# Expert tiles: TensorE issues the two down products between and behind the gate and up products, in front of the transposes

## The chip, the cores and the metric

The kernel runs on one core of a Trainium2 chip. The metric is the device time of one execution in microseconds (us). Three runs of the kernel before took 1197.05, 1183.87 and 1189.6 us; their median is 1189.6 us. One more execution was recorded by the hardware profiler and took 1199.32 us.

## The reference

Eight sequences of 512 positions with 128 features pass through six residual steps: a mixture of experts, rotary attention with 16 heads, the same mixture of experts again, a low-rank feed-forward, causal attention, and the feed-forward again. The change lies in the mixture of experts, which is computed twice:

```
logits = xt @ router_w.T
topk_vals, topk_idx = jax.lax.top_k(logits, TOP_K)
...
for e in range(E):
    ge = jnp.sum(jnp.where(topk_idx == e, g, jnp.zeros_like(g)), axis=-1)
    h = jax.nn.silu(xt @ w_gate[e]) * (xt @ w_up[e])
    out = out + ge[:, None] * (h @ w_down[e])
```

There are 8 experts, each token goes to 2 of them, the hidden width is 256, and all is float32.

## The kernel before, in words

Tokens are sorted by expert in memory, and `expert_stage` works through them in 72 tiles of 128 rows (`TILES`: 64 for two copies of 4096 tokens, and one more for each expert). It runs twice, as `moe_a` and as `moe_b`, and nothing else runs on TensorE (PE) meanwhile. Each tile goes through these steps, with the names that the profile shows:

- SyncE loads the tile `x` (L1779). PE transposes it into `xt_ps` (L1833). ScalarE (ACT) rounds it to `hi` (L1867), and VectorE (DVE) takes the rest as `lo` (L1885).
- PE computes gate and up side by side, 512 columns wide, as three products into `up_ps`: `hi` with the rounded weights (L1816), `lo` with the rounded weights (L1817), `hi` with the rest of the weights (L1818). Here they are called first, second and third up product.
- ACT computes the silu of the gate half (L1856), DVE multiplies it with the up half to `h` (L1879).
- PE transposes the two halves of `h` into `ht_ps` (L1827), ACT copies them to `ht` (L1863). PE multiplies each half with the expert's down weights, two down products that add up in `y_ps` (L1841). `ht` is the stationary operand, the one that a weight load (LDWEIGHTS, engine PEld in the profile) brings into the array. Each of these float32 products is two weight loads and two matmuls in the trace, so a tile has four of each.
- DVE copies `y_ps` to `y` (L1896), and GpSimd (POOL) scatters its rows to memory (L1794).

Every engine has its own program, and semaphores join them. The order on an engine is written by hand in a function `iteration(t)`; `t.after(k)` is the tile k places later. So in the turn of tile t, PE works on tile t (up products), tile t-1 (transposes of `h`), tile t+2 (transpose of `x`) and tile t-2 (down products). `skewed` writes turns -2 to 7 and the last ones straight out, and puts turns 8 to 63 in a loop of 7 trips with 8 turns each. `expert` is read into a register by a load (L1822), and the operand's address is worked out by register steps, which the order of instructions shows as ISA or REGISTER_ALU; waits that stand in front of them are theirs.

Around the change, PE waits for `lo_done` before the up products, for `h_done` before the transposes of `h`, for `x_loaded` before that of `x`, and for `ht_copied` (of ACT, L1863) and `y_copied` (of DVE, L1896) before the down products. Buffers `up_ps`, `ht_ps`, `ht`, `y_ps`, `hi` and `lo` are double; `x`, `place` and `y` are eightfold.

Of the kernel before, what the change touches and what calls it, by code (L numbers as in the profile page):

```python
# [126 lines left out]
def skewed(engine, iteration, lead, lag=0, n=B, ways=2):  # L127

    first, last = max((lag + ways - 1) // ways, 1), (n - lead) // ways
    for t in range(-lead, ways * first):
        iteration(Unit(t // ways, t % ways, n, ways))
    with engine.Fori(first, last) as pair:
        for k in range(ways):
            iteration(Unit(pair, k, n, ways))
    for t in range(ways * last, n + lag):
        iteration(Unit(t // ways, t % ways, n, ways))
# [1153 lines left out]
E = 8  # L1292
# [450 lines left out]
def expert_stage(nc, name, const, w, r, slots, beside):  # L1743
# [3 lines left out]
    with ExitStack() as ctx:  # L1747
# [9 lines left out]
        ht = [sb(f"ht{k}", [P, 2, P]) for k in range(2)]  # L1757
# [4 lines left out]
        y_ps = [ps(f"y_ps{k}", [P, D]) for k in range(2)]  # L1762
# [3 lines left out]
        xt_done, hi_done, lo_done, up_done, silu_done, h_done, ht_done, ht_copied, y_done, y_copied = [  # L1766
            sem(n) for n in ("xt_done", "hi_done", "lo_done", "up_done", "silu_done", "h_done", "ht_done",
                             "ht_copied", "y_done", "y_copied")]

        with nc.Block(no_gpsimd_drain=True) as block:  # L1770
            @block.sync
            def _(sp):
                def iteration(t):
                    if at := t.after(AHEAD):

                        if t.after(AHEAD - WAYS):
                            sp.wait_ge(place_done, t.u + AHEAD - WAYS + 1)
                        row = sp.value_load(r["start"][0:1, bass.ds(at.u, 1)], min_val=0, max_val=X_ROWS - P)
                        sp.dma_start(x[at.par][:], slots["x"][bass.ds(row, P), :]).then_inc(x_loaded[at.par], 16)  # L1779

                skewed(sp, iteration, lead=AHEAD, n=TILES, ways=WAYS)
# [21 lines left out]
            @block.tensor  # L1803
            def _(pe):
                expert_of = [pe.alloc_register(f"{name}_expert{k}") for k in range(WAYS)]

                def iteration(t):
                    if at := t.after(0):
                        expert = pe.snap(expert_of[at.par], min_val=0, max_val=E - 1)
                        pe.wait_ge(lo_done, at.u + 1)  # L1810
                        if t.after(-2):

                            pe.wait_ge(h_done, at.u - 1)
                        k = at.par % 2
                        one = bass.ds(expert, 1)
                        nc.tensor.matmul(up_ps[k][:], hi[k][:], w["hi"][:, one, :], start=True, stop=False)  # L1816
                        nc.tensor.matmul(up_ps[k][:], lo[k][:], w["hi"][:, one, :], start=False, stop=False)  # L1817
                        nc.tensor.matmul(up_ps[k][:], hi[k][:], w["lo"][:, one, :], start=False,  # L1818
                                         stop=True).then_inc(up_done, 1)
                    if at := t.after(1):  # L1820

                        pe.reg_load(expert_of[at.par], r["expert"][0:1, bass.ds(at.u, 1)])  # L1822
                    if at := t.after(-1):

                        pe.wait_ge(h_done, at.u + 1)
                        for c in range(2):
                            last = nc.tensor.transpose(ht_ps[at.par % 2][:, c, :], h[at.par % 2][:, c, :],  # L1827
                                                       const["ident"][:])
                        last.then_inc(ht_done, 1)
                    if at := t.after(2):  # L1830
                        pe.wait_ge(x_loaded[at.par], 16 * (at.pair + 1))

                        nc.tensor.transpose(xt_ps[at.par % 2][:], x[at.par][:, 0:D], const["ident"][:]).then_inc(xt_done, 1)  # L1833
                    if at := t.after(-2):
                        expert = pe.snap(expert_of[at.par], min_val=0, max_val=E - 1)
                        pe.wait_ge(ht_copied, at.u + 1)
                        if at.after(-2):

                            pe.wait_ge(y_copied, at.u - 1)
                        for c in range(2):  # L1840
                            last = nc.tensor.matmul(y_ps[at.par % 2][:], ht[at.par % 2][:, c, :],  # L1841
                                                    w["down"][:, bass.ds(expert * 2 + c, 1), :],
                                                    start=(c == 0), stop=(c == 1))
                        last.then_inc(y_done, 1)

                skewed(pe, iteration, lead=2, lag=2, n=TILES, ways=WAYS)

            @block.scalar
# [200 lines left out]
```

## Time and profile before

| | |
|---|---|
| runs, median | 1189.6 us |
| profiled execution, its own time | 1199.32 us |
| span of that execution, first to last instruction | 1197.5 us |
| stage a, up products of the first to the last tile | 124.1 to 232.7 us |
| stage b, the same | 839.9 to 948.4 us |
| PE busy in 120 to 240 us | 112.13 of 120 us |
| ACT busy there | 60.50 us |
| DVE busy there | 75.27 us |
| POOL busy there | 69.26 us |
| granted TensorE clock there | 1.00 |

The profiled execution is 0.8% above the median of the runs. A busy time is the time in which an instruction of that engine was in work, and the granted clock is a share of 2.4 GHz. A timeline row begins with the start and the duration of a group of like instructions; where a row holds several (x2, x4), the duration runs from the first one's start to the last one's end. Ends of matmuls are modelled by the profiler, and one matmul begins before the end of the one ahead of it is reached, so the distance of two starts tells the time that PE spends on the former.

### The profile page before, as it was taken

The page shows a single profiled execution, that of the slowest core. Times are in us where ns is not written, and L with a number is a line of the kernel's source. Part 1 is how long each engine was busy: PE and PEld are TensorE (multiplying, and loading weights), DVE is VectorE, ACT ScalarE, POOL GpSimd, SP SyncE. Part 2 cuts the span into 40 slices and gives each one's busy share as a digit, 9 for nine tenths or more (in the row PEclk, how much of TensorE's full clock was granted, in tenths as well). Part 3 has the DMA queues.
Part 4 walks back from the last instruction along what each step waited for, and adds up shares of the span by engine and source line. Part 5 has one row for each costly group of instructions (what it writes and reads, how often), then busy time and mean ns, then how long its engine had stood idle before and what let it go on. Part 6 is the DMA issues. An engine that isn't in the chain of part 4 may idle for free. (4 is left out here: it accounts for less than half of the span.)

```text
span 1197.5 us, 20033 instructions
## 1 busy us (share of the span) xinstructions
PE 869.8 (73%) x5072; PEld 493.9 (41%) x5073; DVE 813.5 (68%) x2266; ACT 565.1 (47%) x1083; POOL 410.7 (34%) x459
## 2 busy tenths in 40 slices
PE   2231899824688889888889898861999726589857
PEld 1121788711233333333333333320888613356524
DVE  5456566565887889898888878425676548467654
ACT  1001455450376566666566666621555415345446
POOL 4676466631101131414131312024566611021033
PEclk9999999955799899999899989755899959889979
DMA  9412333234433334334233320002322134211033
GB/s 228 74 50 74 80 87 87 67 90 116 110 96 81 90 77 112 91 98 99 64 74 80 83 71 17 21 28 47 87 87 87 60 115 123 61 36 53 27 104 116
DMA packets 122184, 97.17 MB, mean 81 GB/s; under 512 B 24192, under 2 KB 107648, under 8 KB 122112
## 3 DMA queue, kind: packets, MB, share of 16 engines
q1 hardware_dynamic: 113408, 78.21, 25.6%
q0 software_dynamic: 8704, 18.11, 4.5%
q8 instruction: 33, 0.54, 0.2%
q14 instruction: 39, 0.32, 0.1%
HBM read 54.50 MB, written 41.22 MB: 80 GB/s over the span
## 5 line engine op out<-in xcount | busy, mean ns | idle before, releaser
L1221 DVE TENSOR_REDUCE heads_row_max<-heads_ring_ps 128x2 f32<-128x1024 f32 x256 | 311.3, 1221 | 76.1 <-PE heads_ring_ps L1001 75.3
L1152 ACT ACTIVATE heads_prob<-heads_ring_ps 128x1024 f32<-128x1024 f32 x256 | 257.3, 1022 | 158.1 <-PE heads_ring_ps L982 157.8
L970 PE MATMUL heads_value_ps<-heads_prob,heads_vx 128*32 128x512 f32 x1024 | 148.6, 655 | 5.0 <-ACT heads_prob L1152 4.8
L1001 PE MATMUL heads_ring_ps<-heads_kx,heads_qx 64*128 64x512 f32 x512 | 115.9, 452 | 49.2 <-ACT heads_prob L1152 29.9
L982 PE MATMUL heads_ring_ps<-heads_qx,heads_kx 64*128 64x512 f32 x512 | 129.1, 505 | 10.9 <-DVE heads_row_max L1221 8.9
L982 PEld LDWEIGHTS heads_ring_ps<-heads_qx,heads_kx 64*128 64x128 f32 x512 | 50.2, 195 | 145.7 <-issue 85.9
L1385 POOL DMA_INDIRECT moe_b_sorted_x<-route_xn,route_at_now x64 | 66.8, 1043 | 110.2 <-DVE route_at_now L1515 80.8
L1001 PEld LDWEIGHTS heads_ring_ps<-heads_kx,heads_qx 64*128 64x128 f32 x512 | 51.8, 198 | 84.4 <-issue 39.5
L1794 POOL DMA_INDIRECT moe_a_sorted_y<-moe_a_expert_y,moe_a_expert_place x72 | 68.9, 958 | 49.6 <-issue 30.0
L1794 POOL DMA_INDIRECT moe_b_sorted_y<-moe_b_expert_y,moe_b_expert_place x72 | 68.9, 956 | 43.2 <-issue 28.9
L1385 POOL DMA_INDIRECT moe_a_sorted_x<-route_xn,route_at_now x64 | 65.7, 1026 | 32.4 <-issue 24.5
L930 POOL TENSOR_TENSOR heads_rotated<-heads_by_cos,heads_by_sin 128x512 f32<-128x512 f32 x16 | 20.5, 1283 | 144.5 <-DVE heads_by_sin L1232 144.3
L1879 DVE TENSOR_TENSOR moe_a_expert_h<-moe_a_expert_silu,moe_a_expert_up_ps 128x256 f32<-128x256 f32 x72 | 30.4, 422 | 34.8 <-ACT moe_a_expert_silu L1856 33.8
L1879 DVE TENSOR_TENSOR moe_b_expert_h<-moe_b_expert_silu,moe_b_expert_up_ps 128x256 f32<-128x256 f32 x72 | 30.3, 421 | 33.0 <-ACT moe_b_expert_silu L1856 33.0
L1856 ACT ACTIVATE moe_a_expert_silu<-moe_a_expert_up_ps 128x256 f32<-128x256 f32 x72 | 27.6, 383 | 50.0 <-PE moe_a_expert_up_ps L1818 49.9
L1856 ACT ACTIVATE moe_b_expert_silu<-moe_b_expert_up_ps 128x256 f32<-128x256 f32 x72 | 27.6, 383 | 49.9 <-PE moe_b_expert_up_ps L1818 49.9
L1841 PE MATMUL moe_a_expert_y_ps<-experts_down,moe_a_expert_ht 128*128 x288 | 44.7, 278 | 0.0
L1841 PE MATMUL moe_b_expert_y_ps<-experts_down,moe_b_expert_ht 128*128 x288 | 44.7, 278 | 0.0
L108 PE MATMUL route_a_xt_ps<-ident,route_xn 128*128 128x128 f32 x32 | 8.9, 434 | 44.3 <-DVE route_xn L1575 44.3
L1841 PEld LDWEIGHTS moe_a_expert_y_ps<-experts_down,moe_a_expert_ht 128*128 128x128 f32 x288 | 37.8, 191 | 1.2 <-issue 0.4
L1841 PEld LDWEIGHTS moe_b_expert_y_ps<-experts_down,moe_b_expert_ht 128*128 128x128 f32 x288 | 37.8, 191 | 1.0 <-issue 0.2
L970 PEld LDWEIGHTS heads_value_ps<-heads_prob,heads_vx 128*32 128x32 f32 x1024 | 20.8, 111 | 39.9 <-issue 28.4
(315 smaller groups left out, 1882.2 us busy)
## 6 DMA issues: line engine op xcount, KB each, us to landing
heads_qx<-heads_spilled SPq DMA_DIRECT2D x128, 64.0 KB, 2.3
heads_kx<-heads_spilled SPq DMA_DIRECT2D x128, 64.0 KB, 2.2
heads_spilled<-heads_hi SPq DMA_DIRECT2D x48, 128.0 KB, 2.4
moe_a_expert_x<-moe_a_sorted_x SPq DMA_DIRECT2D x72, 66.0 KB, 1.8
moe_b_expert_x<-moe_b_sorted_x SPq DMA_DIRECT2D x72, 66.0 KB
heads_result<-moe_a_sorted_y SPq DMA_DIRECT2D x8, 512.0 KB, 4.5
heads_spilled<-heads_lo SPq DMA_DIRECT2D x32, 128.0 KB, 2.4
ffn_a_result<-moe_b_sorted_y SPq DMA_DIRECT2D x8, 512.0 KB, 4.2
```

Source lines behind the costliest of these rows:

```text
L108: last = nc.tensor.transpose(self.xt_ps[:, i * P:(i + 1) * P], self.xn[par][:, i, 0:D], self.const["ident"][:])
L930: nc.gpsimd.tensor_tensor(rotated[:], by_cos[:], by_sin[:], ALU.add).then_inc(rope_done, 1)
L970: last = nc.tensor.matmul(value_ps[32 * j:32 * j + 32, :], vx[at.par][:, c, 4 * g + j, :], prob[2 * (s % 2) + j // 2][:, j % 2, :], start= ...
L982: last = nc.tensor.matmul(ring_ps[score_turn(at, n) % 3][:, low, :], rows(kx[at.par], head)[:, c * P:(c + 1) * P], rows(qx[at.par], head), ...
L1001: last = nc.tensor.matmul(ring_ps[max_turn(at, n) % 3][:, low, :], rows(qx[at.par], head)[:, tile * P:(tile + 1) * P], rows(kx[at.par], he ...
L1152: nc.scalar.activation(prob[n % 4][:], ring_ps[score_turn(now, n) % 3][:], ACT.Exp, scale=float(DH) ** -0.5).then_inc(exp_done, 1)
L1221: nc.vector.tensor_reduce(row_max[:, q, :, slot % 2, tile], ring_ps[max_turn(at, n) % 3][:], AX_X, ALU.max).then_inc(row_max_done, 1)
L1385: nc.gpsimd.indirect_dma_start(slots["x"], bass.IndirectOffsetOnAxis(ap=w["at_now"][par][:, i, j:j + 1], axis=0), w["xn"][par][:, i, :], N ...
L1794: nc.gpsimd.indirect_dma_start(slots["y"], bass.IndirectOffsetOnAxis(ap=place[at.par][:, 0:1], axis=0), y[at.par][:], None).then_inc(y_sto ...
L1841: last = nc.tensor.matmul(y_ps[at.par % 2][:], ht[at.par % 2][:, c, :], w["down"][:, bass.ds(expert * 2 + c, 1), :], start=(c == 0), stop= ...
L1856: nc.scalar.activation(silu[at.par % 2][:], up_ps[at.par % 2][:, 0:HID], ACT.Silu).then_inc(silu_done, 1)
L1879: nc.vector.tensor_tensor(h[at.par % 2][:], silu[at.par % 2][:].rearrange("p (c h) -> p c h", c=2), up_ps[at.par % 2][:, HID:].rearrange(" ...
```

## The change

In PE's `iteration(t)`, the down products of tile t-2 leave the end of the turn. The first goes between the second and the third up product of tile t, the second behind the third up product. With them goes their wait for `ht_copied` and `y_copied`, which now stands between the second and the third up product. The transposes of `h` and of `x` come behind all five products. No other engine's program is changed, and no instruction is added or taken away.

```diff
--- before.py
+++ after.py
@@ -1804,19 +1804,37 @@
             def _(pe):
                 expert_of = [pe.alloc_register(f"{name}_expert{k}") for k in range(WAYS)]
 
-                def iteration(t):
-                    if at := t.after(0):
-                        expert = pe.snap(expert_of[at.par], min_val=0, max_val=E - 1)
-                        pe.wait_ge(lo_done, at.u + 1)
+                def down(at, c, done):
+                    expert = pe.snap(expert_of[at.par], min_val=0, max_val=E - 1)
+                    product = nc.tensor.matmul(y_ps[at.par % 2][:], ht[at.par % 2][:, c, :],
+                                               w["down"][:, bass.ds(expert * 2 + c, 1), :],
+                                               start=(c == 0), stop=(c == 1))
+                    if done:
+                        product.then_inc(y_done, 1)
+
+                def iteration(t):
+                    now, past = t.after(0), t.after(-2)
+                    if now:
+                        expert = pe.snap(expert_of[now.par], min_val=0, max_val=E - 1)
+                        pe.wait_ge(lo_done, now.u + 1)
                         if t.after(-2):
 
-                            pe.wait_ge(h_done, at.u - 1)
-                        k = at.par % 2
+                            pe.wait_ge(h_done, now.u - 1)
+                        k = now.par % 2
                         one = bass.ds(expert, 1)
                         nc.tensor.matmul(up_ps[k][:], hi[k][:], w["hi"][:, one, :], start=True, stop=False)
                         nc.tensor.matmul(up_ps[k][:], lo[k][:], w["hi"][:, one, :], start=False, stop=False)
+                    if past:
+                        pe.wait_ge(ht_copied, past.u + 1)
+                        if past.after(-2):
+
+                            pe.wait_ge(y_copied, past.u - 1)
+                        down(past, 0, False)
+                    if now:
                         nc.tensor.matmul(up_ps[k][:], hi[k][:], w["lo"][:, one, :], start=False,
                                          stop=True).then_inc(up_done, 1)
+                    if past:
+                        down(past, 1, True)
                     if at := t.after(1):
 
                         pe.reg_load(expert_of[at.par], r["expert"][0:1, bass.ds(at.u, 1)])
@@ -1831,17 +1849,6 @@
                         pe.wait_ge(x_loaded[at.par], 16 * (at.pair + 1))
 
                         nc.tensor.transpose(xt_ps[at.par % 2][:], x[at.par][:, 0:D], const["ident"][:]).then_inc(xt_done, 1)
-                    if at := t.after(-2):
-                        expert = pe.snap(expert_of[at.par], min_val=0, max_val=E - 1)
-                        pe.wait_ge(ht_copied, at.u + 1)
-                        if at.after(-2):
-
-                            pe.wait_ge(y_copied, at.u - 1)
-                        for c in range(2):
-                            last = nc.tensor.matmul(y_ps[at.par % 2][:], ht[at.par % 2][:, c, :],
-                                                    w["down"][:, bass.ds(expert * 2 + c, 1), :],
-                                                    start=(c == 0), stop=(c == 1))
-                        last.then_inc(y_done, 1)
 
                 skewed(pe, iteration, lead=2, lag=2, n=TILES, ways=WAYS)
```

This is PE's order in one turn of a tile, before, written straight out ahead of the loop of stage a; the names are those of the steps above, and the turn's register step for the first up product stands just ahead of the first row.

```order
L1816 MATMUL moe_a_expert_up_ps<-moe_a_finish_hi,moe_a_expert_hi 128x512
L1817 MATMUL moe_a_expert_up_ps<-moe_a_finish_hi,moe_a_expert_lo 128x512
L1818 REGISTER_ALU
L1818 MATMUL moe_a_expert_up_ps<-moe_a_finish_lo,moe_a_expert_hi 128x512
L1822 TENSOR_LOAD moe_a_tables_expert
L1827 MATMUL moe_a_expert_ht_ps<-ident,moe_a_expert_h 128x128 [waits moe_a_expert_h_done]
L1827 MATMUL moe_a_expert_ht_ps<-ident,moe_a_expert_h 128x128
L1833 MATMUL moe_a_expert_xt_ps<-ident,moe_a_expert_x 128x128 [waits moe_a_expert_x_loaded7]
L1841 ISA [waits moe_a_expert_y_copied,moe_a_expert_ht_copied]
L1841 MATMUL moe_a_expert_y_ps<-experts_down,moe_a_expert_ht 128x128
L1841 ISA
L1841 MATMUL moe_a_expert_y_ps<-experts_down,moe_a_expert_ht 128x128
```

Before, the turn ends with the down products, and their wait stands behind both kinds of transposes.

The same turn of PE in the changed kernel; the new line numbers are 1825, 1826 and 1834 for the three up products, 1809 for the down products, 1845 and 1851 for the transposes.

```order
L1825 MATMUL moe_a_expert_up_ps<-moe_a_finish_hi,moe_a_expert_hi 128x512
L1826 MATMUL moe_a_expert_up_ps<-moe_a_finish_hi,moe_a_expert_lo 128x512
L1808 ISA [waits moe_a_expert_y_copied,moe_a_expert_ht_copied]
L1809 MATMUL moe_a_expert_y_ps<-experts_down,moe_a_expert_ht 128x128
L1834 REGISTER_ALU
L1834 MATMUL moe_a_expert_up_ps<-moe_a_finish_lo,moe_a_expert_hi 128x512
L1808 ISA
L1809 MATMUL moe_a_expert_y_ps<-experts_down,moe_a_expert_ht 128x128
L1840 TENSOR_LOAD moe_a_tables_expert
L1845 MATMUL moe_a_expert_ht_ps<-ident,moe_a_expert_h 128x128 [waits moe_a_expert_h_done]
L1845 MATMUL moe_a_expert_ht_ps<-ident,moe_a_expert_h 128x128
L1851 MATMUL moe_a_expert_xt_ps<-ident,moe_a_expert_x 128x128 [waits moe_a_expert_x_loaded1]
```

The two down products moved up by one and two up products, the wait for `ht_copied` and `y_copied` moved up with the first one, and the transposes moved to the end.

## Rows read from the trace of the kernel before

**Rows 1.** Windows by stage: busy us (and instructions) per engine, granted clock, DMA

```profile
core 0: us, PE busy (x) PEld busy (x) DVE busy (x) ACT busy (x) POOL busy (x), PEclk, DMA share, GB/s
120.00:240.00 120.00, 112.13 (x720) 95.46 (x720) 75.27 (x288) 60.50 (x217) 69.26 (x76) 1.00 0.29 81
836.00:958.00 122.00, 112.18 (x720) 95.60 (x720) 76.46 (x288) 60.50 (x217) 74.82 (x82) 0.95 0.27 79
1040.00:1120.00 80.00, 66.03 (x351) 44.71 (x351) 52.90 (x193) 33.61 (x90) 14.52 (x24) 0.91 0.16 47
```

**Rows 2.** Waits of 123:240: who waited for what; total us, times, longest

```profile
ACT moe_a_expert_silu L1856 <- PE moe_a_expert_up_ps L1818: 49.9, 71, 1.2
POOL moe_a_sorted_y L1794 <- issue: 30.0, 60, 0.6
PEld moe_a_expert_up_ps L1816 <- issue: 1.5, 6, 0.3
```

**Rows 3.** Tile views: count, duration ns min/median/max, first and last start us

```profile
L1816 PE MATMUL moe_a_expert_up_ps<-moe_a_finish_hi,moe_a_expert_hi x72: 473/481/789, 124.1 to 232.7; 128*128 x72
L1816 PE MATMUL moe_b_expert_up_ps<-moe_b_finish_hi,moe_b_expert_hi x72: 475/476/792, 839.9 to 948.4; 128*128 x72
```

**Rows 4.** Timeline, PE, one tile's turn: start us, us, engine line op tiles

```profile
170.60 0.47 PE L1816 MATMUL moe_a_expert_up_ps<-moe_a_finish_hi,moe_a_expert_hi 128*128 x1
170.92 0.39 PE L1817 MATMUL moe_a_expert_up_ps<-moe_a_finish_hi,moe_a_expert_lo 128*128 x1
171.15 0.40 PE L1818 MATMUL moe_a_expert_up_ps<-moe_a_finish_lo,moe_a_expert_hi 128*128 x1
171.38 0.38 PE L1827 MATMUL moe_a_expert_ht_ps<-ident,moe_a_expert_h 128*128 128x128 f32 x2
171.60 0.27 PE L1833 MATMUL moe_a_expert_xt_ps<-ident,moe_a_expert_x 128*128 128x128 f32 x1
171.71 0.61 PE L1841 MATMUL moe_a_expert_y_ps<-experts_down,moe_a_expert_ht 128*128 x4
172.07 0.48 PE L1816 MATMUL moe_a_expert_up_ps<-moe_a_finish_hi,moe_a_expert_hi 128*128 x1
```

**Rows 5.** Lines, two weight loads: count, busy us, mean ns, idle before

```profile
L1841 PEld LDWEIGHTS moe_a_expert_y_ps<-experts_down,moe_a_expert_ht 128*128 128x128 f32 x288 | 37.8, 191 | 1.2 <-issue 0.4
L1833 PEld LDWEIGHTS moe_a_expert_xt_ps<-ident,moe_a_expert_x 128*128 128x128 f32 x72 | 10.3, 144 | 22.5 <-DMA moe_a_expert_x<-moe_a_sorted_x 22.4
```

**Rows 6.** Timeline, end of stage a (last tile): DVE, PE, weight loads, ACT

```profile
234.07 0.42 DVE L1879 TENSOR_TENSOR moe_a_expert_h<-moe_a_expert_silu,moe_a_expert_up_ps 128x256 f32<-128x256 f32 x1 [0.73 <-ACT moe_a_expert_silu L1856]
234.55 0.20 PEld L1827 LDWEIGHTS moe_a_expert_ht_ps<-ident,moe_a_expert_h 128*128 128x128 f32 x2 [0.46 <-DVE moe_a_expert_h L1879]
234.55 0.44 PE L1827 MATMUL moe_a_expert_ht_ps<-ident,moe_a_expert_h 128*128 128x128 f32 x2 [0.27 <-DVE moe_a_expert_h L1879]
235.03 0.37 ACT L1863 COPY moe_a_expert_ht<-moe_a_expert_ht_ps 128x256 f32<-128x256 f32 x1 [0.72 <-PE moe_a_expert_ht_ps L1827]
235.54 0.52 PEld L1841 LDWEIGHTS moe_a_expert_y_ps<-experts_down,moe_a_expert_ht 128*128 128x128 f32 x4
235.55 0.71 PE L1841 MATMUL moe_a_expert_y_ps<-experts_down,moe_a_expert_ht 128*128 x4
```

**Rows 7.** Timeline, ACT in the tile's turn of group 4

```profile
171.58 0.38 ACT L1856 ACTIVATE moe_a_expert_silu<-moe_a_expert_up_ps 128x256 f32<-128x256 f32 x1 [0.65 <-PE moe_a_expert_up_ps L1818]
171.86 0.37 ACT L1863 COPY moe_a_expert_ht<-moe_a_expert_ht_ps 128x256 f32<-128x256 f32 x1
```

**Rows 8.** Timeline, weight loads around one jump back of the loop

```profile
185.33 0.53 PEld L1841 LDWEIGHTS moe_a_expert_y_ps<-experts_down,moe_a_expert_ht 128*128 128x128 f32 x4
186.03 0.19 PEld L1816 LDWEIGHTS moe_a_expert_up_ps<-moe_a_finish_hi,moe_a_expert_hi 128*128 128x128 f32 x1 [0.17 <-issue]
186.74 0.23 PEld L1827 LDWEIGHTS moe_a_expert_ht_ps<-ident,moe_a_expert_h 128*128 128x128 f32 x2 [0.18 <-issue]
```

## The prediction, made before the changed kernel ran

> **What bounds the kernel now.** I read the windows first, since the edit touches two stretches alone. In both expert stages PE is busy for 112 us of 120 and 122, and DVE, ACT and POOL for 60 to 77 [rows 1]. The waits agree: the longest repeated wait is ACT's for the third up product, 71 times, so ACT waits for PE. POOL starts a scatter every turn with idle time of its own, and PE's weight loads wait for "issue" only now and then, 1.5 us in all at the first up product [rows 2]. The first up product runs from 124.1 to 232.7 us in stage a and from 839.9 to 948.4 in stage b [rows 3]: 71 turns in 108.6 us, 1.53 us each.
>
> The timeline then shows one turn [rows 4]. From one first up product (170.60) to the next (172.07) it is 1.47 us, and the starts leave no hole: 0.22 us for the two transposes of h, 0.11 for that of x, 0.23 for the second and third up product each. From the first down matmul (171.71) to the next first up product it is 0.36, and that product's record starts early, since its distance to the second one is 0.32 instead of 0.23; together four down matmuls and one up product make 0.68, so 0.45 and 0.23. **The turn is seven short slots of 0.11 and three long ones of 0.23.** PE is the bound by its own streaming, and the remaining 0.06 us per turn are holes, the largest at the loop's jump back [rows 8].
>
> **The change part by part.** It removes and adds nothing, on PE or on any queue; SP's loads and POOL's scatters keep their places.
>
> 1. *The slots.* The ten slots have the same sizes in any order, so where nothing waits the turn stays at 1.47 us: cost 0. Their cover is PE's own work; nothing is freed.
>
> 2. *The wait that moves.* The transposes of h (tile t-1) now stand behind both down products, and the next turn's first down product needs their result, through ACT's copy. Before, the way from these transposes to their down products was a whole turn and 0.33 us more. Now PE has only this to do between them: the rest of the turn and two up products, 0.22 + 0.11 + 0.23 + 0.23 = 0.79 us [rows 4]. What the way takes is seen bare at the end of the stage, where nothing else runs: load for the transposes at 234.55, copy by ACT at 235.03 for 0.37, to 235.40, weight load of the down product at 235.54 [rows 6]. **That is 0.99 us from load to load.** So the first down product is late in each turn, and queued behind it on PE are the third up product (ACT's silu waits for it), the second down product, and the transposes, which are the start of the next such way. The two pieces close a ring, once per turn: new turn = (load of the first down product to load of the transposes) + 0.99.
>
> 3. *The first piece of the ring.* PE's streaming alone: in the bare case the first down matmul takes 0.71 us for four in place of 0.61 when its load is hidden [rows 4, 6], so it streams 0.10 after its load; then 0.45 for four short slots and 0.23, and the transposes' stream comes 0.78 after the first load. The bare transposes took 0.44 in place of 0.38 [rows 4, 6], 0.06 from load to stream, so their load counts at 0.72. PE could also be slower in issuing than in streaming, because the wait stops it at the register step and what follows must be issued afresh. After the jump back that can be seen: the load of the transposes comes 0.71 after that of the first up product, marked as 0.18 of "issue", with three products, a register load and some register steps between [rows 8]. The ring has five products there, two more: at nothing each it is 0.71, at one slot of 0.11 each 0.93. Between 0.72 and 0.93 I take 0.76, near the row that is closest in kind, the streaming one. The ring is 0.76 + 0.99 = **1.75 us, 0.28 above 1.47**.
>
> From the copy's end to that load it is 0.14 us, while the transposes' load, which waits directly for h, starts 0.06 after the end of h (234.07 + 0.42) [rows 6]: the down product's wait is carried by the register step ahead of it.
>
> The Trainium skill (Advanced Engine Details and Errata, Sequencer Loop) says that an engine instruction waits for its semaphore in a queue while others can be read and queued behind it. By that rule nothing would have to be issued afresh, the first piece would be the streaming 0.72, and the time about 1220. The 0.18 of issue and the 0.14 do not bear it out for a wait that a register step carries.
>
> 4. *Bounds of the ring.* Smallest: 0.72, and a release as quick as that of the transposes, 0.06 for 0.14: 0.72 + 0.91 = 1.63. Largest: 0.93 + 0.99 = 1.92.
>
> 5. *ACT in the ring.* In the old turn the copy starts 0.28 after silu (171.58, 171.86), so silu, not the transposes, released it [rows 7]. In the new one silu starts 0.43 after the third up product as now, the copy could start 0.71 after it, and the transposes, 0.45 behind that product, release the copy only at 0.87. ACT adds nothing.
>
> 6. *Other waits.* The up products' wait for lo has the transpose of x a turn and 0.1 ahead, now longer turns: cost 0. The wait for `y_copied` is for a copy two turns back: 0. POOL scatters one tile per turn and its turn gets longer: 0. At the end of a stage the down products of the last tile but one go ahead of the last transposes, 0.45 us at most, which I leave to the range.
>
> 7. *What the longer ring swallows.* The holes at the jump back, in front of the first up product, lie beside the ring's ACT part and vanish: 1.5 us per stage [rows 2]. Those in front of the transposes are in the ring.
>
> **Sum.** The ring is closed from turn 3 to turn 71, 69 times: 69 x 0.28 = 19.3, less 1.5, is 17.8 us per stage, 35.6 for both. On the profiled execution's own time 1199.3 + 35.6 = 1235; that execution is 9.7 us above the median of the runs, and on the median, which a comparison uses, 1189.6 + 35.6 = **1225 us**, 3% slower. The bounds of step 4: at 1.63 69 x 0.16 = 11.0, less 1.0, twice 20 us, 1210; at 1.92 69 x 0.45 = 31.1, less 1.5, twice 59 us, 1249.
>
> **The rivals.**
>
> *The down products come in time* (chance 0.10), the one on the other side: if the way through ACT fits in 0.79 us, PE streams on and the time stays near 1190. The transposes' 0.38 [rows 4], 0.04 to the copy and the copy's 0.37 [rows 6] are 0.79 already; the release and the load would have to take nothing. From that point on it decides, and the 0.14 measured speaks against it. The same time comes out if the order makes no difference for another reason.
>
> *Weight loads bound the short slots* (0.04). Then a load under a 512-column product would be free. Before, five of the short slots precede a long load (four down loads and the first up product's, near 191 ns in the record), two a short one (transposes, 144 ns) [rows 5]. After it are four and three, because the second down product is now followed by a transpose; if a slot behind which a short load stands took half of 0.11, the change would win 0.05 us a turn, 7 us, 1183. But the two transposes of h and that of x, with short loads behind them, are 0.11 apart like the down matmuls [rows 4], so loads don't set the slots. The Trainium skill (TensorE: Matmul & The Clock Gate, Back-to-back issue gap) says that the spacing of a stream of load and matmul pairs is set by both. The equal spacing at unequal loads does not bear it out here.
>
> *The ring, and the clock falls too* (0.10). PE would be busy for 1.47 of 1.75 us, 84%. A later stretch with 66 us of 80, 83%, has a granted clock of 0.91, the expert stages 1.00 and 0.95 [rows 1]. At 0.91, 18% of the time at 1.2 GHz in place of 2.4, PE's parts of the ring, some 0.7 + 0.2, double there: 0.18 x 0.9 x 138 = 22 us on top, 1247. Against it: the holes would be short ones of 0.3 us.
>
> **How the numbers follow.** My forecast, the ring at full clock, has 0.76. Time predicted: 1225 us. The range must hold the ring's bounds, 1210 to 1249, and the runs' own spread of 6 us around the median, which moves the lower one to 1204; the clock's case ends at 1247. So 1204 to 1249; the two cases near 1190 and below lie outside it with 0.14. A measurement of this kernel can tell about 1% from no change, 12 us. Slower by over 1%: the forecast and the clock's case, 0.86, less a little for the lower edge, 0.85. Within 1%: the first rival and most of the second, 0.12. Faster: 0.03.
>
> **What would show it.** In the turn's timeline of the changed kernel, starts of the first up product 1.7 to 1.8 us apart (right), or 1.47 (step 2 wrong). The load of the first down product with idle time before it, released by ACT's copy of ht, some 0.3 us a turn in the waits (step 2). The distance from that load to the transposes' load: 0.72 says streaming, 0.9 says issue (step 3). ACT's copy released by PE's transposes, no longer following silu by 0.28 (step 5). No waits for issue at the first up product (step 7). Clock near 1.00 in both stages, else the third rival. I would be wrong above all if PE passed the wait later than the program's order has it, or if the bare 0.99 us at the stage's end were longer than the same way in the loop.

## The result, and the profile after

The changed kernel is slower: 1234.84 us in the median of four runs (1227.93 to 1235.69) against 1187.31 us for the kernel before (1183.87 to 1197.05). The two medians alone give a ratio of 1.040; the comparison's own estimate is 1.0347 with a 95% interval of 1.0273 to 1.0421, and the ratios further down are such estimates too, not quotients of the medians beside them. In the later comparisons the kernel before had medians of 1196.06, 1193.41 and 1196.38 us, over 13, 23 and 13 runs, so the cost is nearer to 40 us than to the 47.5 between the first two medians. Of the runs below, the profiled execution with both down products behind the third up product is a slow one, 1225.70 us, where the other three of that kernel have a median of 1211.56.

The profiled execution took 1235.69 us, 36.4 more than that of before. The windows of the two expert stages, with the columns of [rows 1]:

```profile
core 0: us, PE busy (x) PEld busy (x) DVE busy (x) ACT busy (x) POOL busy (x), PEclk, DMA share, GB/s
120.00:265.00 145.00, 131.55 (x720) 96.87 (x720) 79.34 (x289) 72.47 (x219) 73.33 (x75) 0.98 0.25 73
860.00:1000.00 140.00, 128.52 (x714) 94.53 (x712) 75.49 (x284) 66.18 (x214) 69.58 (x75) 0.96 0.22 67
```

The two tile views show where the time went, first up product of stage a and of stage b:

```profile
L1825 PE MATMUL moe_a_expert_up_ps<-moe_a_finish_hi,moe_a_expert_hi x72: 474/492/787, 123.6 to 252.2; 128*128 x72
L1825 PE MATMUL moe_b_expert_up_ps<-moe_b_finish_hi,moe_b_expert_hi x72: 478/492/787, 858.0 to 986.1; 128*128 x72
```

From the first to the last of them it is 128.6 and 128.1 us, where it was 108.6 and 108.5 [rows 3]. **The stages take 20.0 and 19.6 us more, together 39.6**; the rest of the program came out 3 us shorter in this execution. PE's busy time rose from 112 to 131.55 us in stage a though it computes the same. A busy time counts from an instruction's start to its modelled end, and matmuls that stand less densely overlap less. The granted clock is 0.98 and 0.96 in these windows, where it was 1.00 and 0.95 in those of [rows 1], which end elsewhere; between the first and the last up product alone it is 1.00 in stage a and 0.98 in stage b, in both kernels.

The waits of stage a, with the columns of [rows 2]:

```profile
ACT moe_a_expert_silu L1863 <- PE moe_a_expert_up_ps L1834: 56.3, 71, 1.4
PEld moe_a_expert_y_ps L1809 <- issue: 23.4, 64, 0.8
PEld moe_a_expert_up_ps L1825 <- issue: 5.2, 22, 0.4
PE moe_a_expert_y_ps L1809 <- ACT moe_a_expert_ht L1870: 0.6, 1, 0.6
```

The weight loads of the down products now stand idle for 23.4 us in 64 places, 0.37 each; before they had 0.4 us in all [rows 5]. The profile puts it down to "issue", not to ACT. The first up product's loads have 5.2 us of issue in 22 places, where it was 1.5 in 6 [rows 2].

One plain turn on the timeline, weight loads (PEld), ACT, and of PE the first up products and the transposes of h:

```profile
171.38 0.49 PE L1825 MATMUL moe_a_expert_up_ps<-moe_a_finish_hi,moe_a_expert_hi 128*128 x1
172.03 0.30 PEld L1809 LDWEIGHTS moe_a_expert_y_ps<-experts_down,moe_a_expert_ht 128*128 128x128 f32 x2 [0.36 <-issue]
172.25 0.19 PEld L1834 LDWEIGHTS moe_a_expert_up_ps<-moe_a_finish_lo,moe_a_expert_hi 128*128 128x128 f32 x1
172.36 0.42 PEld L1809 LDWEIGHTS moe_a_expert_y_ps<-experts_down,moe_a_expert_ht 128*128 128x128 f32 x2
172.78 0.20 PEld L1845 LDWEIGHTS moe_a_expert_ht_ps<-ident,moe_a_expert_h 128*128 128x128 f32 x2
172.79 0.39 ACT L1863 ACTIVATE moe_a_expert_silu<-moe_a_expert_up_ps 128x256 f32<-128x256 f32 x1 [0.75 <-PE moe_a_expert_up_ps L1834]
172.81 0.40 PE L1845 MATMUL moe_a_expert_ht_ps<-ident,moe_a_expert_h 128*128 128x128 f32 x2
173.12 0.49 PE L1825 MATMUL moe_a_expert_up_ps<-moe_a_finish_hi,moe_a_expert_hi 128*128 x1
173.25 0.37 ACT L1870 COPY moe_a_expert_ht<-moe_a_expert_ht_ps 128x256 f32<-128x256 f32 x1
173.78 0.30 PEld L1809 LDWEIGHTS moe_a_expert_y_ps<-experts_down,moe_a_expert_ht 128*128 128x128 f32 x2 [0.37 <-issue]
```

The first up products are 1.74 us apart, where [rows 4] has 1.47. The ring can be read off: from the first down load (172.03) to the load of the transposes (172.78) 0.75, from there to ACT's copy (173.25) 0.47, the copy 0.37, and 0.16 to the next turn's first down load (173.78), 1.75 in all. The load of 172.03 had been idle for 0.36 us. The copy starts 0.46 us after silu, where it was 0.28 [rows 7]: the transposes release it now. The wait itself lies on the register step at L1808, which the views leave out: in this turn ACT's copy ends at 173.63, that step runs from 173.66 to 173.73, and the down load starts at 173.78.

### The profile page after: what moved, and what is told of

Read it like the earlier page. It is cut to its first block and busy times, and to the rows that moved or that the text cites. A ratio compares the mean times of both kernels' runs of the same rounds, so it can differ in the third digit from the quotient of the medians.

```text
span 1233.8 us, 19903 instructions
## 1 busy us (share of the span) xinstructions
PE 905.1 (73%) x5072; PEld 495.5 (40%) x5073; DVE 815.7 (66%) x2266; ACT 580.7 (47%) x1083; POOL 411.0 (33%) x459
## 5 line engine op out<-in xcount | busy, mean ns | idle before, releaser
L930 POOL TENSOR_TENSOR heads_rotated<-heads_by_cos,heads_by_sin 128x512 f32<-128x512 f32 x16 | 20.5, 1283 | 147.4 <-DVE heads_by_sin L1232 147.3
L1809 PE MATMUL moe_a_expert_y_ps<-experts_down,moe_a_expert_ht 128*128 x288 | 61.5, 297 | 1.2 <-ACT moe_a_expert_ht L1870 1.1
L1809 PE MATMUL moe_b_expert_y_ps<-experts_down,moe_b_expert_ht 128*128 x288 | 61.3, 296 | 1.1 <-ACT moe_b_expert_ht L1870 1.1
L1809 PEld LDWEIGHTS moe_a_expert_y_ps<-experts_down,moe_a_expert_ht 128*128 128x128 f32 x288 | 49.5, 191 | 27.8 <-issue 24.2
L1809 PEld LDWEIGHTS moe_b_expert_y_ps<-experts_down,moe_b_expert_ht 128*128 128x128 f32 x288 | 49.4, 190 | 28.0 <-issue 24.4
L1886 DVE TENSOR_TENSOR moe_b_expert_h<-moe_b_expert_silu,moe_b_expert_up_ps 128x256 f32<-128x256 f32 x72 | 30.3, 421 | 39.6 <-ACT moe_b_expert_silu L1863 32.6
L1851 PE MATMUL moe_b_expert_xt_ps<-ident,moe_b_expert_x 128*128 128x128 f32 x72 | 20.3, 282 | 23.2 <-DMA moe_b_expert_x<-moe_b_sorted_x 23.2
```

The source lines that it names most:

```text
L930: nc.gpsimd.tensor_tensor(rotated[:], by_cos[:], by_sin[:], ALU.add).then_inc(rope_done, 1)
L1809: product = nc.tensor.matmul(y_ps[at.par % 2][:], ht[at.par % 2][:, c, :], w["down"][:, bass.ds(expert * 2 + c, 1), :], start=(c == 0), st ...
L1886: nc.vector.tensor_tensor(h[at.par % 2][:], silu[at.par % 2][:].rearrange("p (c h) -> p c h", c=2), up_ps[at.par % 2][:, HID:].rearrange(" ...
```

## Experiments

The theory is the ring: down products wait for ACT's copy, which waits for the transposes, which stand behind the previous turn's down products. Two rivals stand against it. **The split**: parting the up products, an accumulation over three products, costs the time itself. **The issue**: in this order PE's register steps and register load keep its instructions from being ready, as the profile's word suggests.

| kernel | median us | ratio to the kernel before, 95% | first to last up product, stages a and b, us |
|---|---|---|---|
| down products one tile later | 1195.83 | 1.0008 (0.9962 to 1.0054) | 108.4, 108.8 |
| both behind the third up product | 1215.49 | 1.019 (1.009 to 1.029) | 120.1, 119.6 |
| both in front of the first | 1304.38 | 1.0978 (1.0875 to 1.1082) | 166.4, 166.2 |
| transposes ahead of the second down product | 1206.89 | 1.0136 (1.0053 to 1.022) | 115.7, 116.4 |
| changed, two copies by ACT | 1272.12 | 1.0665 (1.0585 to 1.0746) | 147.2, 147.3 |
| before, two copies by ACT | 1190.13 | 0.9982 (0.9941 to 1.0024) | 107.9, 108.3 |
| before, PE straight out | 1189.02 | 0.9979 (0.994 to 1.0018) | 105.4, 105.6 |
| changed, PE straight out | 1224.33 | 1.0261 (1.0202 to 1.0321) | 123.6, 123.8 |
| changed, straight out, copy in halves | 1205.19 | 1.01 (1.0009 to 1.0192) | 116.1, 116.3 |
| both behind the third, straight out | 1193.62 | 0.9991 (0.9944 to 1.0039) | 110.2, 111.2 |

**Down products one tile later.** PE's order is that of the change; POOL's scatter and DVE's copy follow.

```diff
-                    now, past = t.after(0), t.after(-2)
+                    now, past = t.after(0), t.after(-3)
...
-                skewed(pe, iteration, lead=2, lag=2, n=TILES, ways=WAYS)
+                skewed(pe, iteration, lead=2, lag=3, n=TILES, ways=WAYS)
```

> The changed order on PE stays word for word, but the down products, DVE's copy of y and POOL's scatter take tile t-3 in place of t-2, so the wait for ht is for a copy one turn older. The ring: the way from the transposes to the down products (0.99 us) has a whole turn more, so it no longer binds; first up products 1.47 us apart in a plain turn, about 109 us from the first to the last in each stage, time 1187 to 1197 as before the change. Rival, the split: parting the up products by others costs the 0.28 us itself; then 1.75 us a turn and 1235. Rival, the issue: register steps between the products keep PE from being issued in time in this order; then also 1.75 and 1235.

The time is that of the kernel before. The tile view of the first up product, and the waits' row for the loads of the down products:

```profile
L1825 PE MATMUL moe_a_expert_up_ps<-moe_a_finish_hi,moe_a_expert_hi x72: 473/478/791, 124.8 to 233.2; 128*128 x72
PEld moe_a_expert_y_ps L1809 <- issue: 0.2, 1, 0.2
```

The up products are split as in the change and the register steps are the same, yet 108.4 us and 0.2 us of idle time are left of 128.6 and 23.4. Neither the split nor the issue of this order costs anything by itself that the stage shows; the age of the `ht` that is waited for does.

**Both behind the third up product.**

```diff
+                    if now:
+                        nc.tensor.matmul(up_ps[k][:], hi[k][:], w["lo"][:, one, :], start=False,
+                                         stop=True).then_inc(up_done, 1)
                     if past:
                         pe.wait_ge(ht_copied, past.u + 1)
...
-                    if now:
-                        nc.tensor.matmul(up_ps[k][:], hi[k][:], w["lo"][:, one, :], start=False,
-                                         stop=True).then_inc(up_done, 1)
```

> Both down products and their wait stand behind the third up product, still in front of the transposes. The ring is shorter by one long slot (0.23): 0.49 to 0.53 from the first down load to the load of the transposes, 1.00 on, so 1.50 to 1.55 us a turn; 1235 less 138 x 0.2 to 0.25, 1200 to 1207. Rival, the split: the up products are together again, so 1.47 and 1187 to 1197. Rival, the issue: as many register steps as in the change, 1.75 and 1235.

Faster than the change, as the ring has it, but by less than forecast: the stages take 120.1 and 119.6 us, 8.5 less than in the change, where 1200 to 1207 would be 14 to 17.5 less in each. By the split they should be those of before, by the issue those of the change, so both rivals are out. The granted clock between the first and the last up product is 1.00 and 0.98, as in the change. Timeline, loads of the down products and of the transposes between them, in a turn of the loop:

```profile
174.78 0.55 PEld L1809 LDWEIGHTS moe_a_expert_y_ps<-experts_down,moe_a_expert_ht 128*128 128x128 f32 x4
175.41 0.20 PEld L1845 LDWEIGHTS moe_a_expert_ht_ps<-ident,moe_a_expert_h 128*128 128x128 f32 x2
176.41 0.57 PEld L1809 LDWEIGHTS moe_a_expert_y_ps<-experts_down,moe_a_expert_ht 128*128 128x128 f32 x4
```

The second piece is 1.00 as before (175.41 to 176.41), the first 0.63 (174.78 to 175.41), where I had 0.49 to 0.53. So here something besides streaming takes 0.1 us; the last run below shows that it goes with the loop.

**Both in front of the first up product.** The two `down` calls and their wait stand ahead of the first `if now:`.

```diff
+                    if past:
+                        pe.wait_ge(ht_copied, past.u + 1)
...
+                        down(past, 0, False)
+                    if past:
+                        down(past, 1, True)
                     if now:
                         expert = pe.snap(expert_of[now.par], min_val=0, max_val=E - 1)
```

> Both down products and their wait stand in front of the first up product. The ring is longer by two long slots: 1.19 to 1.25 us from load to load, 1.00 on, 2.2 us a turn, 0.45 more than in the change; 1235 + 138 x 0.45, 1297. Rival, the split: the up products are together again, 1187 to 1197. Rival, the issue: 1235.

The up products are together, and it is by far the slowest. The rivals' 1187 to 1235 are out, and the ring's direction and size hold, 7 us short of the measured. A turn on the timeline, loads and ACT:

```profile
175.37 0.52 PEld L1809 LDWEIGHTS moe_a_expert_y_ps<-experts_down,moe_a_expert_ht 128*128 128x128 f32 x4 [0.76 <-issue]
176.51 0.35 PEld L1845 LDWEIGHTS moe_a_expert_ht_ps<-ident,moe_a_expert_h 128*128 128x128 f32 x2
176.91 0.38 ACT L1863 ACTIVATE moe_a_expert_silu<-moe_a_expert_up_ps 128x256 f32<-128x256 f32 x1 [1.53 <-PE moe_a_expert_up_ps L1836]
177.20 0.37 ACT L1870 COPY moe_a_expert_ht<-moe_a_expert_ht_ps 128x256 f32<-128x256 f32 x1
177.72 0.52 PEld L1809 LDWEIGHTS moe_a_expert_y_ps<-experts_down,moe_a_expert_ht 128*128 128x128 f32 x4 [0.76 <-issue]
```

The first piece is 1.14 (175.37 to 176.51), less than I had. The second is 1.21, not 1.00: silu (176.91) starts after the load of the transposes, and the copy follows it by 0.29 (177.20). Here silu is in the ring, because the third up product stands directly in front of the transposes. The turn is 2.35 here and mostly 2.30.

**Transposes ahead of the second down product.**

```diff
-                    if past:
-                        down(past, 1, True)
-                    if at := t.after(1):
-
-                        pe.reg_load(expert_of[at.par], r["expert"][0:1, bass.ds(at.u, 1)])
                     if at := t.after(-1):
...
+                    if past:
+                        down(past, 1, True)
+                    if at := t.after(1):
+
+                        pe.reg_load(expert_of[at.par], r["expert"][0:1, bass.ds(at.u, 1)])
```

> As the change, but the transposes of h stand between the third up product and the second down product. The up products are split as in the change and the first down product waits at the same place; only the transposes, the start of the way through ACT, come one down product (0.22 us) earlier. The ring: 0.50 from load to load and 1.00 on, or 0.05 more because ACT's copy then follows silu: 1.50 to 1.55 us a turn, 1200 to 1207. Rival, the split, and rival, the issue: nothing that they name has changed, 1.75 us a turn and 1235.

1206.89, in the ring's range, with the split and the place of the wait as in the change. In the loop plain turns are mostly 1.53 to 1.61. This speaks against the split once more. Against the issue it says less than I expected of it: the transposes have passed the register load (`reg_load`) too, and the 28 us are what both moves make together.

**ACT copies twice.** The same line in the changed kernel and in the kernel before; it writes a tile that is not read.

```diff
+                        nc.scalar.copy(spare[at.par % 2][:], ht_ps[at.par % 2][:])
                         nc.scalar.copy(ht[at.par % 2][:], ht_ps[at.par % 2][:]).then_inc(ht_copied, 1)
```

> The changed kernel; ACT copies ht_ps a second time, into a tile that nobody reads, just ahead of the copy that the down products wait for. The ring: the copy that is waited for ends one copy slot later, some 0.27 us (the distance at which ACT's next operation follows a copy), so 2.02 us a turn, 1235 + 138 x 0.27 = 1272. Rivals, the split and the issue: ACT has 72 of 145 us busy and is not what PE waits for, so 1235.

> The same second copy in the kernel before. There the way from the transposes to the down products has 1.80 us and takes 0.99, so 0.27 more is hidden: 1.47 us a turn and 1187 to 1197. If a busier ACT cost time by itself, whatever PE's order, it would be slower here too, by up to 37 us.

1272.12 against 1272 forecast, and no difference in the kernel before. Timeline of the changed kernel with two copies, in one of the turns behind the loop, loads and copies:

```profile
261.20 0.30 PEld L1810 LDWEIGHTS moe_a_expert_y_ps<-experts_down,moe_a_expert_ht 128*128 128x128 f32 x2 [0.69 <-issue]
261.87 0.25 PEld L1846 LDWEIGHTS moe_a_expert_ht_ps<-ident,moe_a_expert_h 128*128 128x128 f32 x2
262.40 0.37 ACT L1871 COPY moe_a_expert_spare<-moe_a_expert_ht_ps 128x256 f32<-128x256 f32 x1
262.67 0.38 ACT L1872 COPY moe_a_expert_ht<-moe_a_expert_ht_ps 128x256 f32<-128x256 f32 x1
263.20 0.30 PEld L1810 LDWEIGHTS moe_a_expert_y_ps<-experts_down,moe_a_expert_ht 128*128 128x128 f32 x2 [0.70 <-issue]
```

The second copy starts 0.27 after the first; it ends at 263.05, and the first down product's load follows after 0.15. The turn is 2.00 where the changed kernel has 1.72 in the same turns. The profile calls the idle time of that load "issue" again, 0.70 us in place of 0.42 in those turns, though it grew by just what ACT was given to do: **here "issue" is a wait for ACT that a register step carries.** That is shown by this pair and by the first run. The pair also rules out the other wait that the same step carries, the one for `y_copied`: DVE's work is the same in both.

**PE's turns straight out**, in the kernel before and in the changed one.

```diff
-                skewed(pe, iteration, lead=2, lag=2, n=TILES, ways=WAYS)
+                for t in range(-2, TILES + 2):
+                    iteration(Unit(t // WAYS, t % WAYS, TILES, WAYS))
```

> The kernel before, PE's 74 turns of an expert stage written straight out, without the loop of 7 trips. It tells what the 0.06 us per turn beyond 1.47 are. If they are the jump back and the register steps of the loop's first turns, 71 x 1.47 = 104.5 us from the first to the last up product in place of 108.6, about 8 us less in both stages, 1180. If reading the longer program costs as much, no difference or slower.

> The changed kernel, PE's turns written straight out. The ring at 1.75 us a turn in all 69 turns: 124.5 us from the first to the last up product in place of 128.5, 8 us less in both stages, 1227; the register steps that the loop adds in its first two turns, ahead of the first down product and of the transposes, would then have lain in the ring. If the ring swallows the loop's holes, as I had it in the prediction, the stage is the same within 1 us and the time 1235.

The stages of the kernel before shrink by 3.2 and 2.9 us, less than the 4 that I had, and its turns are 1.46 to 1.49 almost throughout; the time, 0.9979 of before, can't be told from no change. The stages of the changed kernel shrink by 5.0 and 4.3 us, so it paid more for the loop, not less. Its ring without the loop, loads, the transposes on PE, and ACT's copy:

```profile
174.68 0.30 PEld L1809 LDWEIGHTS moe_a_expert_y_ps<-experts_down,moe_a_expert_ht 128*128 128x128 f32 x2 [0.42 <-issue]
175.35 0.25 PEld L1845 LDWEIGHTS moe_a_expert_ht_ps<-ident,moe_a_expert_h 128*128 128x128 f32 x2
175.46 0.38 PE L1845 MATMUL moe_a_expert_ht_ps<-ident,moe_a_expert_h 128*128 128x128 f32 x2
175.88 0.37 ACT L1871 COPY moe_a_expert_ht<-moe_a_expert_ht_ps 128x256 f32<-128x256 f32 x1
176.40 0.30 PEld L1809 LDWEIGHTS moe_a_expert_y_ps<-experts_down,moe_a_expert_ht 128*128 128x128 f32 x2 [0.42 <-issue]
```

0.67 from the first down load to the transposes' (174.68 to 175.35), 1.05 from there to the next (176.40), 1.72 in all. One turn in eight is still 1.80; the run leaves ACT's turns in their loop, and in those turns ACT's copy starts 0.07 later after the transposes' load.

**Copy in halves**, with PE straight out.

```diff
-                        pe.wait_ge(ht_copied, past.u + 1)
+                        pe.wait_ge(ht_copied, 2 * past.u + 1)
...
+                        pe.wait_ge(ht_copied, 2 * past.u + 2)
                         down(past, 1, True)
...
-                        nc.scalar.copy(ht[at.par % 2][:], ht_ps[at.par % 2][:]).then_inc(ht_copied, 1)
+                        for c in range(2):
+                            nc.scalar.copy(ht[at.par % 2][:, c, :], ht_ps[at.par % 2][:, c, :]).then_inc(ht_copied, 1)
```

> The changed kernel with PE's turns straight out (there 1.72 us a turn, 123.6 us from the first to the last up product of stage a, 1224 us); ACT copies ht in two halves of 128 columns, and the first down product waits for the first half alone, the second for both. The ring, if ACT's copy is in it: a copy of half the columns takes 0.28 in place of 0.37, so 1.63 us a turn, 118 us a stage, about 1213. Rival, PE's own issue in this order: ACT has only more to do and PE one wait more, so 1.72 or more a turn and 1224 or more.

The turn is 1.62, as the ring has it, and the time even lower than forecast:

```profile
174.83 0.30 PEld L1809 LDWEIGHTS moe_a_expert_y_ps<-experts_down,moe_a_expert_ht 128*128 128x128 f32 x2 [0.32 <-issue]
175.51 0.25 PEld L1846 LDWEIGHTS moe_a_expert_ht_ps<-ident,moe_a_expert_h 128*128 128x128 f32 x2
176.03 0.43 ACT L1873 COPY moe_a_expert_ht<-moe_a_expert_ht_ps 128x128 f32<-128x128 f32 x2
176.45 0.30 PEld L1809 LDWEIGHTS moe_a_expert_y_ps<-experts_down,moe_a_expert_ht 128*128 128x128 f32 x2 [0.32 <-issue]
```

ACT has more to do and PE one wait more, and still each stage is 7.5 us shorter than straight out with one copy, 15 of the 19 us between the two medians. The first down load (176.45) comes 0.42 after the start of the copies, where it was 0.52 (175.88 to 176.40).

**Both behind the third, straight out.** The changes of the second run and of the straight-out run together.

> Both down products behind the third up product, in front of the transposes, as in the run in which they were 1.64 us a turn and 1215, now with PE's turns straight out. If the 0.1 us above my 1.50 to 1.55 were the register steps that the loop adds between the first down product and the transposes, with no long product there to cover them: 1.50 to 1.55 a turn, 110 us from the first to the last up product of a stage in place of 120, about 1197. If the way through ACT is longer than I had it in this order: 1.64 and about 1211, better only by the loop's jumps.

```profile
174.81 0.52 PEld L1809 LDWEIGHTS moe_a_expert_y_ps<-experts_down,moe_a_expert_ht 128*128 128x128 f32 x4 [0.23 <-issue]
175.35 0.20 PEld L1845 LDWEIGHTS moe_a_expert_ht_ps<-ident,moe_a_expert_h 128*128 128x128 f32 x2
176.36 0.56 PEld L1809 LDWEIGHTS moe_a_expert_y_ps<-experts_down,moe_a_expert_ht 128*128 128x128 f32 x4
```

The turns are 1.55 on average (110.2 / 71), at the upper end of what I had, the first piece is 0.54 (174.81 to 175.35) in place of 0.63, and the time is that of the kernel before. So the 0.1 us go with the loop. That its register steps take them, since no long product covers them in that order, fits the trace but was not parted from the rest of the loop: there is one step more (L1840) ahead of the register load, and that load ends at 175.36, just before the load of the transposes (175.41). No run beat the kernel before by more than its measurement can tell.

## Why the prediction came out as it did, step by step

The time forecast was 1225 us with a range of 1204 to 1249; 1234.84 lies inside, and the increase was forecast as 35.6 us where the stages show 39.6. The other 5.8 us between 1225 and 1234.84 lie in the base: the sum starts from 1189.6, the median of three runs, where the later medians of the same kernel are 1193.41 to 1196.38.

- **Step 1, the slots**: held. With one tile more between transposes and down products the same order runs at 1.46 to 1.48 us in most of the loop's plain turns.
- **Step 2, the way of 0.99**: held, 1.00 in the loop and 1.05 straight out. The bare way at a stage's end [rows 6] was a good measure of it. That it would be named ACT's in the waits was wrong: it stands under "issue".
- **Step 3, the first piece of 0.76**: right in its streaming; that 0.76 met the measured 0.75 is luck. Step 3 puts 0.78 between the first down load and the stream of the transposes, and both traces have it, the loop (172.03 to 172.81) and straight out (174.68 to 175.46). The load of the transposes stands 0.03 ahead of that stream in the loop and 0.11 straight out, where step 3 had 0.06. That moves the border between the two pieces and not their sum: 0.75 and 1.00, or 0.67 and 1.05. What was added to the streaming 0.72 for issue was not needed in this piece. From the transposes' stream to the next down load it is 0.97 in the loop and 0.94 straight out; this 0.03 is what the loop costs in a plain turn, 1.75 against 1.72.
- **Step 4, the bounds**: 1.63 to 1.92 hold the plain turn.
- **Step 5, ACT**: held for the change. It is not a property of the way: with the down products in front, silu is in the ring.
- **Step 6, other waits at 0**: nothing in the views speaks against it.
- **Step 7 failed.** The ring was to swallow the holes at the jump back, 1.5 us per stage, and no waits for issue were to be left at the first up product; there are 5.2 us of them. Loads and ACT's copies around one jump back in the changed kernel:

```profile
166.37 0.30 PEld L1809 LDWEIGHTS moe_a_expert_y_ps<-experts_down,moe_a_expert_ht 128*128 128x128 f32 x2 [0.25 <-issue]
167.14 0.20 PEld L1845 LDWEIGHTS moe_a_expert_ht_ps<-ident,moe_a_expert_h 128*128 128x128 f32 x2
167.62 0.37 ACT L1870 COPY moe_a_expert_ht<-moe_a_expert_ht_ps 128x256 f32<-128x256 f32 x1
167.85 0.19 PEld L1825 LDWEIGHTS moe_a_expert_up_ps<-moe_a_finish_hi,moe_a_expert_hi 128*128 128x128 f32 x1 [0.40 <-issue]
168.25 0.36 PEld L1809 LDWEIGHTS moe_a_expert_y_ps<-experts_down,moe_a_expert_ht 128*128 128x128 f32 x2
169.10 0.20 PEld L1845 LDWEIGHTS moe_a_expert_ht_ps<-ident,moe_a_expert_h 128*128 128x128 f32 x2
169.65 0.37 ACT L1870 COPY moe_a_expert_ht<-moe_a_expert_ht_ps 128x256 f32<-128x256 f32 x1
170.28 0.30 PEld L1809 LDWEIGHTS moe_a_expert_y_ps<-experts_down,moe_a_expert_ht 128*128 128x128 f32 x2 [0.39 <-issue]
```

The first turn of a trip begins at 167.85 after 0.40 of issue, more than the 0.17 in [rows 8]. Its first down load comes at 168.25, 1.88 after the one before, and 0.26 after the end of ACT's copy (167.62 + 0.37), where a plain turn has 0.16. From there to the transposes' load it is 0.85 in place of 0.75, from that load to ACT's copy 0.55 in place of 0.47, and from the copy's end (169.65 + 0.37) to the next first down load 0.26 again; that load comes at 170.28, 2.03 after the one before. Against 1.75 the two turns are longer by 0.13 and 0.28, 0.4 us per trip and 2.9 us for seven, about what the loop cost before (108.6 less 105.4 is 3.2). The holes did not vanish; part of them moved into the ring. By the order of instructions, PE's register steps in the loop's first turns now stand between the wait and the first down product, 0.10 in each of the two turns, and between that and the transposes, another 0.10 in the second, where before they stood beside streaming. The 0.08 ahead of the copy is not PE's, since it is there with PE's turns straight out as well; ACT's own loop is the likely cause.

The runs straight out give the size of the miss. The loop adds 5.0 and 4.3 us to the stages of the changed kernel and 3.2 and 2.9 to those of the kernel before, 3.2 us more for the change over both stages, where step 7 took 3.0 off: 6.2 us too little in the sum. Without PE's loop the two kernels differ by 18.2 us in each stage, where the sum has 69 x 0.28 = 19.3: 2.2 us too much over both. Together these are the 4.0 us by which the sum is short. So two terms missed in opposite directions, and that the sum came as near as 4.0 is partly luck.

The rivals: the down products did not come in time; weight loads don't bound the short slots, as the turn of 1.47 in either order shows, and the rule of the Trainium skill weighed there (TensorE: Matmul & The Clock Gate, Back-to-back issue gap) was not borne out by that turn; the clock did not fall to 0.91 in either stage. The Trainium skill's other rule (Advanced Engine Details and Errata, Sequencer Loop) has waits in a queue with others read on behind; the ring of 1.71 that the prediction drew from it is near the 1.72 straight out. But in the loop the ring is 1.75, and the load follows the copy's end only after 0.14 us in [rows 6], 0.15 with two copies, where the transposes' load follows the end of h after 0.06 [rows 6].

## What to carry to other kernels

Where every engine works one turn behind another, write down for each wait the ring that it closes: the way through the other engines, taken bare from the end of the stage, plus what stands on the waiting engine between the wait and the start of that way. It binds as soon as it is longer than the engine's own work per turn, here 1.72 against 1.47, and one move in an order can do that without a new instruction. One more tile of distance gives it all back, 0.1 us out of the way gives 0.1 us a turn; and what a loop adds can hide beside streaming, 1.47 us in its plain turns with and without it, but lengthens a ring, 1.64 against 1.55 us with both products behind the third.

## What the runs showed of the hardware that was not expected

- A wait that a register step on PE carries appears as "issue" at the next weight load, not as a wait for the engine that releases it: 0.37 us each in 64 turns, 0.70 with two copies by ACT, 0.2 us in the whole stage where ACT has a turn more.
- The loop of 7 trips costs PE 3.2 and 2.9 us in the two stages of the kernel before and 5.0 and 4.3 in the changed one; with the 74 turns straight out no stage got longer.
- ACT's operations start 0.27 to 0.29 us apart where one takes 0.37 or 0.38 us, so a second copy cost the ring 0.28 and not its whole duration.
